# Attention groups of a small vision transformer with experts: router matmuls, weight squares, low halves and a normalisation change their places

**Profiler page.** How to read it: one execution, slowest core, us unless ns; L and a number is a source line. 1 busy time by engine, 2 the same in 40 slices (tenths; PEclk the granted TensorE clock), 3 DMA queues, 4 the chain that set the end, 5 groups by cost and what they waited for, 6 DMA issues and landing times.

```text
span 687.3 us, 15524 instructions
## 1 busy us (share of the span) xinstructions
PE 606.6 (88%) x4542; PEld 468.3 (68%) x4543; DVE 466.6 (68%) x1072; ACT 331.4 (48%) x596; POOL 211.1 (31%) x215
## 2 busy tenths in 40 slices
PE   4999899999999988987478999999999999999981
PEld 2768677787768676555357777777777776777761
DVE  0276778778785876784667766666666666667785
ACT  0455656556555562753214445444444444454434
POOL 1122434442433344217870022222112222221232
PEclk9979889889968775999799999999999999999995
DMA  7142535244342332522221111111111111111603
GB/s 278 58 136 66 180 96 166 80 153 145 102 147 86 89 108 89 151 69 83 74 81 25 30 42 40 40 40 33 34 40 40 41 40 40 40 31 39 217 22 103
DMA packets 56679, 57.97 MB, mean 84 GB/s; under 512 B 22816, under 2 KB 52784, under 8 KB 55376
## 3 DMA queue, kind: packets, MB, share of 16 engines
q1 hardware_dynamic: 52752, 49.63, 24.6%
q0 software_dynamic: 3904, 8.06, 3.4%
HBM read 41.83 MB, written 15.83 MB: 84 GB/s over the span
## 4 chain that ended last, share of the span: by engine, by line
PE 71%; DVE 11%; issue 7%; ACT 4%; another core or an unknown queue 4%; DMA 1%; POOL 1%; ACTq 0%; SPq 0%; DVEq 0%; POOLq 0%
PE bank L679 26%; PE bank L700 12%; PE bank L689 7%; PE bank L540 6%; PE bank L525 4%; PE bank L598 3%; PE bank L551 3%; PE bank L610 3%; PE bank L580 2%; PE bank L667 2%; PE bank L613 1%; DMA con<-consts 1%; PE bank L563 1%; DVE arena L980 1%
## 5 line engine op out<-in xcount | busy, mean ns | idle before, releaser
L679 PE MATMUL bank<-W,arena 128*128 (+1 forms) x1220 | 211.4, 329 | 1.3 <-issue 1.1
L679 PEld LDWEIGHTS bank<-W,arena 128*128 128x128 f16 x1220 | 120.4, 99 | 75.4 <-issue 4.8
L700 PE MATMUL bank<-W,arena 128*128 (+1 forms) x1098 | 105.2, 252 | 21.4 <-DVE arena L1183 18.8
L700 PEld LDWEIGHTS bank<-W,arena 128*128 128x128 f16 x1098 | 95.4, 100 | 30.6 <-DVE arena L1183 20.2
L1509 POOL DMA_INDIRECT ybuf<-arena,slot x43 | 41.8, 972 | 219.8 <-ACT arena L898 215.0
L1183 DVE SCALAR_TENSOR_TENSOR arena<-bank,sct,arena 128x384 f16<-128x384 f32 x86 | 49.1, 613 | 74.6 <-ACT arena L890 74.6
L525 PE MATMUL bank<-arena,par 128*96 128x288 f32 x192 | 65.2, 434 | 10.4 <-DMA con<-consts 9.9
L1197 DVE SCALAR_TENSOR_TENSOR arena<-arena 128x384 f32<-128x384 f32 x122 | 69.6, 570 | 4.2
L884 ACT ACTIVATE arena<-bank,sct 128x384 f32<-128x384 f32 x86 | 50.0, 582 | 43.0 <-PE bank L679 41.6
L689 PE MATMUL bank<-con,arena 128*128 128x128 f32 x366 | 55.9, 288 | 10.6 <-issue 8.0
L1192 DVE TENSOR_SCALAR arena<-bank,sct 128x384 f32<-128x384 f32 x86 | 58.2, 677 | 9.1 <-PE bank L679 8.9
(11 more groups left out here) (156 smaller groups left out, 905.7 us busy)
## 6 DMA issues: line engine op xcount, KB each, us to landing
stage<-w_all SPq DMA_DIRECT2D x9, 1344.0 KB, 6.0
arena<-xT SPq DMA_DIRECT2D x8, 864.0 KB, 4.5
stage<-w_all SPq DMA_DIRECT2D x9, 768.0 KB, 5.0
arena<-dbuf SPq DMA_DIRECT2D x43, 96.0 KB
dbuf<-arena SPq DMA_DIRECT2D x6, 679.0 KB, 7.2
W<-ybuf SPq DMA_DIRECT2D x3, 1152.0 KB, 8.4
xbuf<-arena SPq DMA_DIRECT2D x8, 216.0 KB, 2.3
arena<-xbuf SPq DMA_DIRECT2D x3, 576.0 KB, 6.1
```

What stands on the lines that cost most here:

```text
L679: m = pe.matmul(bank[2 * k + n][:, 0:I // 2], xT16[:, b, lo, tail, :], W16[:, bass.ds(off + at + col, I // 2)], start=(z == 0), stop=(z == ...
L700: m = pe.matmul(bank[6][:, 0:C], hhT[:, lo, ic, :], W16[:, bass.ds(off + at + ic * C, C)], start=(ic == 0 and z == 0), stop=(ic == IC - 1 ...
```

**Old kernel.**

- median of 3 runs: 707.15 us (689.14 to 718.07)
- the profiled execution: 689.14 us, span 687.3 us
- TensorE busy: 606.6 us (88%)
- VectorE busy: 466.6 us (68%)
- ScalarE busy: 331.4 us (48%)
- GpSimd busy: 211.1 us (31%)
- chain that ended last: PE 71%, DVE 11%, issue 7%, ACT 4%

**Reference program.**

```python
h = tok(x)                                       # 64 images x 36 patches, 768 -> 192
attn = einsum('bhnd,bhmd->bhnm', q, k) * SCALE   # 12 heads of 16
attn = attn * (1.0 - temperature * eye)
attn = softmax(attn)
h = layernorm(h + (attn @ v) @ w_proj + b_proj)

flat = h.reshape(-1, 192)                        # 2304 tokens
scores = sqrt(softplus(flat @ gate_w))           # 8 experts
_, indices = top_k(scores + gate_bias, 2)
weights = take(scores, indices); weights /= clip(weights.sum(-1), 1e-6)
y = expert(flat, w1s, w2s, w3s)                  # the shared expert, 192 -> 768 -> 192
routed = sum of the two chosen experts' outputs, weighted
out = layernorm(h + y + routed)
```

**Modification.** The matmuls of the router for group g - 1 are issued after the fourth, fifth and seventh score matmul of the second half, and write to bank 4 instead of bank 3; their reading by ScalarE is waited for before the heads' matmuls instead of before the transposes. The squares of a group's weights are taken by ScalarE at the start of that group (the tail's behind h1T's copies) and no longer at the end of the one before. TensorE's sum over them moves from the first score train to the second, and VectorE's scale behind the second mask. The high halves are written behind the transposed probabilities. VectorE normalises S[1] itself, makes both low halves behind the second extraction of heads, and takes its steps of `between` at other places.

```diff
--- before.py
+++ after.py
@@ -213,6 +213,8 @@
         bank = [ctx.enter_context(nc.psum_tensor(f"bank{i}", [128, 512], F32)) for i in range(8)]
 
         wtotal = bank[5][:, 500:501]
+        logits = bank[4][0:TM, 440:440 + GTILES * E]
+        logits_last = bank[5][0:TM, 400:400 + GTILES * E]
         wtotal_last = bank[6][:, 256:257]
 
         def P(name):
@@ -251,7 +253,7 @@
         s_sub = sem("max_subtracted")
         s_ex = sem("exp_ready")
         s_sr = sem("sums_inverted")
-        s_pn = sem("probs_ready")
+        s_pn = [sem(f"probs_ready{h}") for h in range(2)]
         s_T = sem("probsT_done")
         s_PT = sem("probsT_ready")
         s_O = sem("heads_done")
@@ -363,6 +365,7 @@
         FIN_AT = SH1 + RTILES + 5
 
         EMBED_AFTER = (1, 2, 4, 5, 6, 7)
+        ROUTER_AFTER = (4, 5, 7)
         COUNT_AT = 3
         WEIGHTS_AT = COUNT_AT + 2
         STRAIGHT = SH1
@@ -552,7 +555,7 @@
                                           start=(c == 0), stop=(c == 1))
                     m.then_inc(s_vd, 1)
 
-            def scores(g, h, between=None):
+            def scores(g, h, between=None, routing=False):
                 if h == 0:
                     pe.wait_ge(s_q, g * 2 + 2)
                     pe.wait_ge(s_k, g * 4 + 4)
@@ -565,13 +568,16 @@
                         n += 1
                         if n == 8:
                             m.then_inc(s_S, 1)
-                        if h == 0 and n == 7:
-                            weights_sum(g, wtotal)
                         if between and n in EMBED_AFTER:
                             between(EMBED_AFTER.index(n))
+                        if routing and n in ROUTER_AFTER:
+                            router_tile(g - 1, ROUTER_AFTER.index(n), logits, g * 2 + 1)
+                        if h == 1 and n == 6:
+                            pe.wait_ge(s_sm, g * 2 + 1)
+                            weights_sum(g, wtotal)
 
             def probsT(g, h):
-                wait_apart(pe, s_pn, g * 2 + h + 1)
+                wait_apart(pe, s_pn[h], g + 1)
                 for pair in range(2):
                     for j in range(2):
                         for tp in range(2):
@@ -585,6 +591,9 @@
                 if h == 1:
                     wait_apart(pe, s_oT, g * 4 + 2)
                 else:
+                    if not first(g):
+                        wait_apart(pe, s_lgr, g)
+                    wait_apart(pe, s_wst, g * 4 + 1)
                     pe.wait_ge(s_v, g * 2 + 2)
                     pe.wait_ge(s_sm, g * 2 + 1)
                 wait_apart(pe, s_PT, g * 4 + 2 * h + 2)
@@ -624,14 +633,16 @@
                     if t > 0:
                         m.then_inc(s_hTd, 1)
 
-            def router(g, b0=2):
-                pe.wait_ge(s_h1T, g * 2 + 2)
-                for t in range(GTILES):
-                    for c in range(2):
-                        m = pe.matmul(bank[b0 + 1][0:TM, 400 + t * E:400 + (t + 1) * E], h1T[:, t, c, :],
-                                      wgate[0:HC, c, :], start=(c == 0), stop=(c == 1))
-                m.then_inc(s_lg, 1)
-
+            def router_tile(g, t, o, scores_read):
+                if t == 0:
+                    pe.wait_ge(s_h1T, g * 2 + 2)
+                    if scores_read is not None:
+                        pe.wait_ge(s_sm, scores_read)
+                for c in range(2):
+                    m = pe.matmul(o[:, t * E:(t + 1) * E], h1T[:, t, c, :], wgate[0:HC, c, :],
+                                  start=(c == 0), stop=(c == 1))
+                if t == GTILES - 1:
+                    m.then_inc(s_lg, 1)
 
             def weights_sum(e, o):
                 pe.wait_ge(s_wm, e * 2 + 2)
@@ -732,10 +743,7 @@
                 scores(g, 0, None if last else embed(g + 1, 0))
                 if not start:
                     router_T(g - 1)
-                scores(g, 1, None if last else embed(g + 1, 1))
-                if not start:
-                    router(g - 1)
-                    pe.wait_ge(s_lgr, g)
+                scores(g, 1, None if last else embed(g + 1, 1), routing=not start)
                 probsT(g, 0)
                 if not last:
                     project(g + 1, 0)
@@ -759,7 +767,8 @@
             U(0, 0, 0)
             router_T(GROUPS - 1, 4)
             X(1, 1)
-            router(GROUPS - 1, 4)
+            for t in range(GTILES):
+                router_tile(GROUPS - 1, t, logits_last, None)
             pe.wait_ge(s_lgr, GROUPS)
             for i in range(1, COUNT_AT + 2):
                 step(i, i % 2, shared, shared, counting=(i == COUNT_AT), summing=(i == COUNT_AT + 1))
@@ -779,10 +788,10 @@
         def _(act):
             AC = nc.scalar
 
-            def hT_out(g):
-                if not first(g):
+            def hT_out(g, parts=(0, 1)):
+                if not first(g) and 0 in parts:
                     act.wait_ge(s_h0b, g)
-                for mt in range(2):
+                for mt in parts:
                     act.wait_ge(s_tok, g * 2 + mt + 1)
                     AC.activation(hT[:, mt, :, 0:N], bank[mt][0:HC, 0:GT].rearrange("p (b n) -> p b n", b=G),
                                   ACT.Identity, bias=P("btok")[0:HC, mt:mt + 1]).then_inc(s_hT, 1)
@@ -816,11 +825,10 @@
                 AC.copy(h1T[:, 2, :, :], bank[b0 + 1][0:HC, 0:2 * TM]
                         .rearrange("p (c n) -> p c n", c=2)).then_inc(s_h1T, 1)
 
-            def logits_out(g, b0=2):
+            def logits_out(g, src=logits):
                 act.wait_ge(s_lg, g + 1)
                 if not first(g):
                     act.wait_ge(s_rc, g)
-                src = bank[b0 + 1][0:TM, 400:400 + GTILES * E]
                 AC.activation(rl[:, 1, :], src, ACT.Abs).then_inc(s_ra, 1)
                 AC.copy(rl[:, 0, :], src).then_inc(s_lgr, 1)
                 act.wait_ge(s_ra, g * 3 + 1)
@@ -837,32 +845,37 @@
                     AC.activation(W16[:, bass.ds(e * WF + a, b - a)], stage[:, a:b], ACT.Copy,
                                   scale=wscale[:, 0:1]).then_inc(s_whi, 1)
 
-            def weights_squares(e):
-
-                for i, (a, b) in enumerate(((MAIN, STW), (TAIL, MAIN))):
+            def weights_squares(e, parts=(0, 1)):
+
+                for i in parts:
+                    a, b = ((MAIN, STW), (TAIL, MAIN))[i]
                     wait_apart(act, s_win[i], e * 16 + 16)
                     AC.activation(W16[:, bass.ds(e * WF + a, b - a)], stage[:, a:b], ACT.Square,
                                   accum_out=wsq[:, i:i + 1]).then_inc(s_wm, 1)
 
             def group(g, start=False, last=False):
-                exps(g, 0)
+                weights_squares(g, (0,))
                 if not start:
                     h1T_out(g - 1)
-                weights_hi(g, (0,))
                 if not last:
-                    hT_out(g + 1)
+                    hT_out(g + 1, (0,))
+                weights_squares(g, (1,))
+                exps(g, 0)
+                if not last:
+                    hT_out(g + 1, (1,))
                 if not start:
                     logits_out(g - 1)
                 exps(g, 1)
                 probsT_out(g, 0)
                 if not start:
                     softplus_ln(g - 1)
-                weights_hi(g, (1,))
                 probsT_out(g, 1)
+                weights_hi(g, (0,))
                 if not last:
                     k_out(g + 1)
+                weights_hi(g, (1,))
+                if not last:
                     v_out(g + 1)
-                    weights_squares(g + 1)
 
 
             def scale(i, c):
@@ -918,7 +931,6 @@
             hT_out(0)
             k_out(0)
             v_out(0)
-            weights_squares(0)
             group(0, start=True)
             group(1)
             with act.Fori(2, GROUPS - 1) as g:
@@ -929,7 +941,7 @@
             silu(0, shc[:, SILU_S:SILU_S + 1])
             h1T_out(GROUPS - 1, 4)
             x_hi(1, 1)
-            logits_out(GROUPS - 1, 4)
+            logits_out(GROUPS - 1, logits_last)
             h_hi(0, shc[:, H_S:H_S + 1])
             softplus_ln(GROUPS - 1)
             x_hi(2, 0)
@@ -987,6 +999,12 @@
                 dve.wait_ge(s_mx, g * 2 + h + 1)
                 V.tensor_tensor(s, s, smax[:, h, :].rearrange("p (s o) -> p s o", o=1).to_broadcast([ROWS, 16, N]),
                                 ALU.subtract).then_inc(s_sub, 1)
+
+            def normalise(g, h):
+                dve.wait_ge(s_sr, g * 2 + h + 1)
+                p = S[h][:, :, 0:N]
+                V.tensor_tensor(p, p, ssum[:, h, :].rearrange("p (s o) -> p s o", o=1).to_broadcast([ROWS, 16, N]),
+                                ALU.mult).then_inc(s_pn[h], 1)
 
             def sums(g, h):
                 dve.wait_ge(s_ex, g * 2 + h + 1)
@@ -1148,20 +1166,18 @@
                         next(steps, None)
 
                 mask_max(g, 0)
-                weights_scale(g, wtotal)
                 sums(g, 0)
                 mask_max(g, 1)
```

(14 more changed lines are left out.)

**Estimate beforehand.** The prediction took a loop through VectorE, the weight load and ScalarE to bound each group: 31.3 us of VectorE plus 3.2 us lateness, about 34.5 us, 4.7 more seven times, or 33 us, less some overlap: 736 us, 708 to 758.

**Outcome.** Change in run time: +6.1%.

| | before | after |
|---|---|---|
| median | 702.59 us (12 runs, 689.14 to 718.07) | 737.49 us (12 runs, 726.66 to 740.51) |
| ratio, 95% interval | | 1.0614 [1.0559, 1.0669] |
| the profiled execution, its span | 689.14 us, 687.3 us | 740.51 us, 738.7 us |
| first to eighth group, by GpSimd's inverse root of the variance | 57.91 to 275.73: 217.8 us | 52.43 to 302.25: 249.8 us |
| first scatter of rows | 308.66 us | 336.64 us |

A forecast was written before the change was run, and what follows sets the result against it.

The forecast's parts named there:

- The growth of the period: Attention groups: the period was to become about 34.5 us, 4.7 us more, seven times, or 33 us.
- VectorE's wait for GpSimd's power: Choice chain before the low halves: 4 + 6 steps, the tenth waiting 4.19 us with almost nothing beside it.
- ScalarE 3.2 us late as the closing limb: Refill after the first low half: ScalarE needs 12.8 us to the exponent, VectorE wants it after 9.6.
- the weight load: Start of the refill, from the first low half's end: the 1,344 KB land after 6.0 us.
- the 1.28 us table load: ScalarE ahead of the exponent: the load, which sat in an idle stretch, now adds 1.28 us to the refill.
- VectorE's own cycle: VectorE in one group: put at 31.3 us, 22.8 busy plus the power, the exponent and the small waits.
- The two gaps of TensorE: Before the probabilities' first transposes (1.52 us) and before the projection (1.57 us): both can go.
- The normalisation moved to VectorE: GpSimd's second normalisation, 3.94 us, was to become some 0.8 us on VectorE, by a subtraction of the same shape (0.76).

**Why the prediction was right, and where it was right by luck.**

**The forecast** was 736 us (708 to 758) and clearly slower: 33 us added up for the groups, of which it took some off, so 29 above the 707.15 us that it knew as the median of before. Measured: 737.49 us, ratio 1.0614, which is about 42 us. Direction and time were right, the time in part by luck: the start was too high (702.59 us is the median of twelve) and the loss too low. The forecast's loss was all meant for the groups; the groups gave 28 (the first scatter comes at 336.6 for 308.7 us) and the scatters' stretch behind them, which the forecast didn't mention, 20 in the profiled executions. The growth of the period, forecast at 4.7 us, was 4.6 on average over seven periods (31.1 to 35.7), but that is a mean of unlike ones: six grew by 3.7 us on average and the last by 9.8 (29.8 to 39.6).

**Main cause: VectorE's wait for GpSimd's power, put in front of the low halves.** VectorE takes the choice of experts step by step between its other work. The forecast counted the steps that the change puts ahead of the low halves: four, and six inside the extraction of heads, are ten, and the tenth waits for a 4.19 us power. That was exact: VectorE waits 4.17 us there in each group. With one step fewer ahead of the extraction, and nothing else changed, the kernel took 702.28 us against 737.49, ratio to the kernel before 1.0153 [0.9979, 1.0327] against 1.0614; the seven periods between the groups fell from 249.8 to 233.1 us. So this one step carries the larger part of the loss. Of the 35 us between the two profiled executions, 16.7 are in the periods, about half of the 32.0 us lost there, and 15.5 behind them, in the scatters' stretch, by a way that no run shows.

**Second cause, missed: the router's matmuls in the second score train.** The forecast gave them no term. They stand in front of the last score matmul, and VectorE's second mask needs that one. With the weights' handling put back and the router left in the train, the periods summed to 232.2 us (217.8 in the kernel before); with the router moved behind the train they summed to 212.8. The first of its matmuls waited 1.17 us for ScalarE's copies there and VectorE's wait before the second mask was 2.98 us instead of 0.53. In the changed kernel the first router matmul doesn't wait, so less of the loss is theirs: with one choice step fewer, moving them behind the train took the periods from 233.1 to 223.6 us, and the whole kernel was no faster for it (1.015 [1.0055, 1.0244]). In the changed kernel as it stands their move alone wasn't tried. Step by step the sums read 249.8, 233.1 with one choice step fewer, 223.6 with the router behind the train as well, 212.8 with the rest of the weights' handling put back too, and 217.8 in the kernel before. The terms do not simply add: with the router still in the train, the rest of the weights' handling was worth only 0.9 us (233.1 to 232.2), and behind it 10.8.

**The step that failed: ScalarE 3.2 us late as the closing limb.** The forecast led the loop through the weight load (6 us; 6.2 measured), the squares and the 1.28 us table load to the exponent. All of it was there: VectorE waited 4.54 us for the exponent, of which 0.75 is the wait that it has in the kernel before too, so ScalarE was 3.8 us late, and the period less that is 31.2 us, where the forecast put VectorE's own cycle at 31.3. But it closed nothing. The exponent moved ahead of the tail's squares brought no gain (four executions of 732.57 to 751.09 us), and with the exponent's lateness gone and one step fewer the periods were 230.6 us, against 233.1 with the step alone, which is within what two profiles of the same groups differ by. VectorE merely waited at the next place, for TensorE's second train. The chain that does close goes from the late low halves to the norm, to the rows that TensorE transposes for the router (it stands still for 6.09 us), through a second train of 9.1 us where the kernel before takes 5.1, and back to VectorE. The forecast's period of 34.5 us met the measured 35.0 by luck, since two limbs were nearly equal: VectorE was through with the exponent's sums 0.70 us before the train gave it the second half's scores.

**The clock.** The forecast charged nothing for it. TensorE's granted clock was 0.52 in the first 5 to 6 us of the second train, behind the 6.09 us stop, and 1.00 in the same train of the kernel before; it was 0.52 to 0.64 at this place in five of the seven groups. The same twenty matmuls took 5.27 us there and 2.70 before. By this estimate from the rows of one group, 2.6 of the 4.1 us by which the train is longer are the clock's, and 1.5 those of the router's three pairs and the weights' sum. No run changed the clock alone.

**The two gaps of TensorE** (1.52 and 1.57 us) did go, as forecast (0.72 and none), and gained nothing there, as TensorE waited 6.09 us elsewhere. The normalisation moved to VectorE took 0.76 us as estimated, and hurt nothing: with nearly all but it and the freed transposes undone, the periods were 212.8 us against 217.8 and the kernel was at 1.0025 [0.9982, 1.0069].

**A gain that was missed:** the first group ends 5.5 us earlier (52.43 for 57.91 us), as the weights' handling no longer stands before its heads and it has no choice steps yet (with that handling put back it ends at 57.83 us). Seven periods lost 32.0 us; this is why only 28 are left at the first scatter.

**What stays open:** the 20 us in the stretch from the first scatter of rows to the first store of an expert's rows. In the changed kernel ScalarE stands still there for 31.0 us at a time, VectorE for 21.9 and TensorE for 12.1; in the kernel before it is 15.4, 10.3 and 8.6. The stretch took 80 to 85 us in six of the ten kernels, 90.2 in one and 98 to 100 in three, and eight of them differ only in the groups ahead of it: removing a wait in the groups gave 84.8, and moving the router as well 100.4. Holding the scatters back by 12.4 us brought the stretch of the changed kernel from 100.3 to 80.8 us, but not its time (ratio 1.0662 [1.059, 1.0734]); held back by 7.6 us, the kernel before didn't change (1.0017 [0.9943, 1.0091]).

**What to carry to other kernels.**

When work is taken one piece at a time between other instructions, count the pieces and find the one that waits for another engine: a producer of 4 us must have 4 us of work behind it before its reader comes, and more where that work slows it down (4.19 us became 6.75 here). Small matmuls put into a train are free only behind the last matmul that someone waits for. An engine that has been made to stand still can come back slower: price the stop and what follows it. When two limbs of a loop are nearly equal, shortening one shows nothing, so a forecast has to price each of them, and a wait of 4.5 us in a trace is no proof that it sets the time.

**What the runs showed of the hardware.**

- **GpSimd's power stretches beside VectorE's low halves.** Alone it takes 4.19 us, with the 3.01 us low half (two inputs from SBUF) started just before it, 6.74 to 6.92 in the six groups with one choice step fewer. The kernel before has the same in its normalisation, 1.15 us alone and 3.94 beside the low half. The Trainium skill, SBUF — State Buffer, "SBUF: two separate sides", says that VectorE with two SBUF inputs and GpSimd take a shared pair of ports by an exclusive lock, and the loser waits for the whole instruction; the 2.6 and 2.8 us agree with a wait for what is left of the low half when GpSimd starts (2.7 and 2.9 us). The trace does not agree on the whole instruction in the other direction: the second low half, with two such inputs too, ran its usual 1.82 us beside the power (111.61 to 113.43, the power until 115.63).
- **The table load is placed where the queue has it.** It takes 1.28 us; in the kernel before it stands in a 5.8 us hole ahead of the exponent, in the kernel after right in front of it. The Trainium skill, ScalarE: Activation LUTs, "What ACT_TABLE_LOAD costs", gives about 1283 ns, which this trace shows; the drain of about 1380 ns that the Trainium skill adds to each switch there is not seen here (200.81, the end of the work before, to 202.12, the start of the exponent, is 1.31 us).
- **Scatters and stops.** While GpSimd issues a scatter every 1.27 us, TensorE's expert matmuls come one by one, with 0.4 to 1.1 us of idle time in front of each that the profile can't assign, and then not at all for 12.1 us (in the kernel after). In the 80 us from the first scatter TensorE is busy for 61 us in the kernel before and 48 in the changed one. The timeline of the kernel after, TensorE:

```profile
365.02 0.48 PE L690 MATMUL bank<-W,arena 128*128 128x384 f16 x1 [0.90 <-issue]
366.42 0.80 PE L690 MATMUL bank<-W,arena 128*128 128x384 f16 x2 [0.92 <-issue]
...
370.63 0.48 PE L690 MATMUL bank<-W,arena 128*128 128x384 f16 x1 [0.92 <-issue]
383.22 1.94 PE L711 MATMUL bank<-W,arena 128*128 128x192 f16 x11 [12.11 <-issue]
```
